# A two-layer graph network on one core: x[dst] gathered into nine buffers instead of two, with non-closing edges skipped, and two small VectorE operations fewer per pass of the last stage

## The chip, the cores and the metric

One Trainium2 chip, one of its cores. The metric is the device time of one execution in microseconds, as the median of several runs. "Column" below means one element along the free dimension of a tile of 128 partitions.

## The reference, cut to what matters

100,000 nodes with 128 features, 25,000 edges sorted by destination, fp32. The first layer is a softmax-weighted sum of source rows per destination node, added to x and normalised. The second is a per-destination product of messages, a small matrix product, added and normalised again.

```
gathered = x[src]
scores   = gathered @ W0
w        = softmax of scores within each dst
x        = layernorm(x + segment_sum(w * gathered, dst))        # layer 1
bf       = ssp(ssp(exp(-F*(dist - mu)**2) @ W1 + b1) @ W2 + b2)
msg      = x[src] * edge_attr * bf * cutoff(dist)
node_h   = segment_prod(msg, dst)                               # 1 for a node without edges
out      = layernorm(x + ssp(node_h @ W3 + b3))                 # layer 2
```

Most nodes have no incoming edge. For them both layers are a dense function of x alone. Among the 25,000 drawn destinations 20,189 are different, so 19.2% of the edges do not close a node (are not the last edge of their destination).

## The kernel before, in words

Edges are laid in NT = 196 tiles of 128 edges, in NQ = 49 quads of four tiles. Nodes are laid in NO = 98 octets of 1024 rows (512 KB).

- **Setup** (0 to 35 us): tables and parameters are loaded, VectorE makes index tables and constants in one serial chain of operations (`ch.link`, `ch.settle`: each waits for the one ahead). `find_setup` releases the TensorE part that finds, for each source, its row among the closing edges; `const_ready` (line 649) starts the dense work.
- **A1** (steps i = 0 to 48): octet i gets its dense treatment (bn_stats and statistics on VectorE, squares and output scaling on ScalarE, copies into PSUM on TensorE), while quad i is compared with the sources (`compare_sources`, `use_found`) and its scores are made (`scores`). GpSimd gathers x[src] (`gather_sources`, one indirect DMA for each tile of 128 rows) into the resident array G.
- **Softmax** (about 299 to 319 us): a serial chain of 98-partition operations on VectorE, ScalarE and TensorE.
- **A2** (steps i = 49 to 99): octets 49 to 97 are treated as before. Beside it, quad q = i - 49 is weighted (`weigh`, line 829), transposed, summed by a scan (`running_sum`, line 824) and transposed back; at i = q + 51 `node_sums` (line 838) adds the gathered x[dst] rows `xd` to it and the result U is stored to `node_rows`. GpSimd's `gather_nodes(q)` fetches x[dst] with the index table `xd_idx`, four indirect DMAs per quad, into `xd[q % 2]`. It first waits until `node_sums(q - 2)` has released the buffer. TensorE, ScalarE and SyncE run steps 56 to 91 in a hardware loop of four steps per turn (`sweep4`), the others unrolled; VectorE and GpSimd are unrolled throughout.
- **B** (steps 0 to 52, one quad per step, software pipelined over four steps): GpSimd gathers rows of `node_rows` and scatters finished rows to the output with `out_idx` (a row that closes no node has an index past the bound and is dropped). VectorE does bn_stats of two rows sets (`row_stats`), the variance from them (`variance`, called with 8 and with 4 columns a quantity), factors (`norm_factors`), products, a scan (line 973) and the last statistics (`finish_rows`). ScalarE computes exponentials and logarithms, among them the inverse deviations `brs`.

SyncE issues the dense loads and stores in all stages. The array `work` is one block of memory that each stage cuts up for itself.

Of the kernel before, what the change touches and what calls it, by code (L numbers as in the profile page):

```python
# [4 lines left out]
P = 128  # L5
OCT = 8
QUAD = 4
QE = QUAD * P
# [87 lines left out]
def gnn_kernel(nc, x, src_tiles, dst_tiles, next_tiles, weight_tiles, src_flat, dst_flat, weight_flat, attr,  # L96
# [4 lines left out]
    N, F = x.shape  # L101
# [15 lines left out]
    with ctx:  # L117
# [13 lines left out]
        next_i = sb("next_i", [P, NT], I32)  # L131
        xd_idx = sb("xd_idx", [P, NT], I32)
        out_idx = sb("out_idx", [P, NT], I32)
# [8 lines left out]
        bw = sb("bw", [P, NT])  # L142
        rnode = sb("rnode", [P, NT])
        ident = sb("ident", [P, P])
# [57 lines left out]
        def take2(*free, **kw):  # L202
# [10 lines left out]
        parts = [take(P, dt=BF16).rearrange("p (o c) -> p o c", o=2) for _ in range(2)]  # L213
        statsT = take2(P, dt=BF16)
        srcrow = take2(QE, parts=H, dt=I32)
        ge = [take(QE, dt=F16).rearrange("p (g e) -> p g e", g=2) for _ in range(2)]
        drow_i, dnext_i, prow_i, pnext_i = (take(2, P, parts=H, dt=I32) for _ in range(4))
        dfirst = take(2)
        dcode, dprev, dlow = (take(2, P + 1, parts=H) for _ in range(3))
        dhigh, drest = [take(P + 2, dt=F16).rearrange("p (g e) -> p g e", g=2) for _ in range(2)]  # L220
        arow, bx, RT, xd, U = take2(QE), take2(QUAD, F), take2(QE), take2(QUAD, F), take2(QUAD, F)

        used[0] = 0
# [10 lines left out]
        bst = take2(2 * QUAD, 6)  # L234
        (bsm, bdf, bv2, bdd, bV, bln, brs) = (take2(2 * QUAD) for _ in range(7))
        brc, bnm = take2(QUAD), take2(QUAD)
        yst = take2(QUAD, 6)
        (ysm, ydf, yv2, ydd, yV, yln, yrs, ynm) = (take2(QUAD) for _ in range(8))

# [27 lines left out]
            sem(n) for n in ("soft_dve", "soft_pe", "soft_act", "decay_ready", "decay_stored", "cont_stored"))  # L267
        arow_in, xd_in, u_stored = sem2("arow_in"), sem2("xd_in"), sem2("u_stored")
        bx_ready, bx_T, scan_done, r_T, u_ready = (sem(n) for n in ("bx_ready", "bx_T", "scan_done", "r_T", "u_ready"))
# [30 lines left out]
        SPLIT_OPS = 7  # L300
        SETUP_OPS = 10
        BVAR_OPS, BV_AT = 13, 13
        PROD_OPS, PROD_AT = 4, 4
        Y_OPS, YV_AT = 14, 14

# [11 lines left out]
        def _(sp):  # L317
# [70 lines left out]
            def store_u(q, s):  # L388
                sp.wait_ge(u_ready, q + 1)
                sp.dma_start(quad_rows(node_rows, q), U[s]).then_inc(u_stored[s], 16)  # L390

            load_sources(0, 0, 0)
            load_dense(2, 2, 0)
# [51 lines left out]
        def _(pool):  # L445
# [16 lines left out]
            def gather_nodes(q):  # L462
                wait_past(pool, u_ready, q - 1)
                wait_past(pool, xd_in[q % 2], 64 * (q // 2))
                for j in range(QUAD):
                    gather(xd[q % 2][:, j, :], x, xd_idx, QUAD * q + j, last_node, xd_in[q % 2])

# [32 lines left out]
        def _(dve):  # L500
# [8 lines left out]
            for padded in (dhigh, drest, dfirst, parts[0], parts[1]):  # L509
                ch.add(v.memset(padded, 0.0))  # L510
            ch.settle()
            assert ch.n == SETUP_OPS
# [45 lines left out]
            dve.wait_ge(tab_in, 16 * 13)  # L558
            ch.add(v.tensor_scalar(xd_idx[:, :], dst_i[:, :], float(N - 1), None, ALU.min))
            ch.add(v.tensor_tensor(tmp_t[:, :], dst_i[:, :], next_i[:, :], ALU.is_equal))  # L560
# [18 lines left out]
            ch.add(v.tensor_copy(dfirst[0:H].unsqueeze(2), drow_i[:, :, 0:1]))  # L579

            ch.settle()
            v.sem_inc(find_setup, 1)
# [250 lines left out]
            def node_sums(q, s, h):  # L833

                dve.wait_ge(r_T, q + 1)
                dve.wait_ge(xd_in[s], 64 * (h + 1))
                wait_past(dve, u_stored[s], 16 * h)
                v.tensor_tensor(U[s], psR[:, :].rearrange("p (a b) -> p a b", b=F), xd[s], ALU.add
                                ).then_inc(u_ready, 1)

            def step_a2(i, s, h):
# [39 lines left out]
                else:  # L881
# [7 lines left out]

            bvar, bmul, prod_c, yc = (Chain(dve, c_bvar, BVAR_OPS), Chain(dve, c_bmul, 3),  # L890
                                      Chain(dve, c_prod, PROD_OPS), Chain(dve, c_y, Y_OPS))

            def variance(c, stat, sm_, df_, v2_, dd_, V_, between):

                c.add(v.tensor_tensor(sm_, stat[:, :, 1], stat[:, :, 4], ALU.add))
                c.add(v.tensor_tensor(df_, stat[:, :, 1], stat[:, :, 4], ALU.subtract))
                c.add(v.tensor_tensor(v2_, stat[:, :, 2], stat[:, :, 5], ALU.add))
                between(1)
                c.settle()
                c.add(v.tensor_tensor(dd_, df_, df_, ALU.mult))  # L900
                between(2)
                c.settle()
                c.add(v.scalar_tensor_tensor(V_, dd_, float(F) / 4, v2_, ALU.mult, ALU.add))  # L903

            def finish_rows(q, s, between):

                dve.wait_ge(c_l3, 3 * q + 3)
                yc.begin(q)
                yc.add(v.scalar_tensor_tensor(t_, Z3[s][:, :], 0.0, l3, ALU.max, ALU.add))  # L909
                between(-1)  # L910
                yc.settle()
                wait_past(dve, row_ready, q - 1)
                for j in range(QUAD):
                    yc.add(v.scalar_tensor_tensor(y[s][:, j, :], node_tiles(q)[:, j, :],  # L914
                                                  rnode[:, bass.ds(QUAD * q + j, 1)], t_[:, j * P:(j + 1) * P],
                                                  ALU.mult, ALU.add))
# [6 lines left out]
                variance(yc, yst[s], ysm[s], ydf[s], yv2[s], ydd[s], yV[s], between)  # L923
                yc.end()

            def norm_factors(q, s, n):

                if n == 0:
                    dve.wait_ge(c_norm_r, 2 * q + 2)
                    wait_past(dve, hn_ready[0], q - 1)  # L930
                    bmul.begin(q)
                    bmul.add(v.tensor_tensor(brc[s], brs[s][:, 0:QUAD], cut[:, bass.ds(QUAD * q, QUAD)], ALU.mult))
                    bmul.add(v.tensor_copy(rnode[:, bass.ds(QUAD * q, QUAD)], brs[s][:, QUAD:2 * QUAD]))
                    return
                bmul.settle()
                bmul.add(v.scalar_tensor_tensor(bnm[s], bsm[s][:, 0:QUAD], -0.5, brc[s], ALU.mult, ALU.mult))
                bmul.end()
# [38 lines left out]
            def row_stats(q, s, h, between):  # L976

                dve.wait_ge(row_in[s], 64 * (h + 1))
                dve.wait_ge(ur_in[s], 16 * (h + 1))
                wait_past(dve, c_bmul, 3 * (q - 1))  # L980
# [7 lines left out]
                variance(bvar, bst[s], bsm[s], bdf[s], bv2[s], bdd[s], bV[s], between)  # L988
                bvar.end()
# [13 lines left out]
            def step_b(i, s, h):  # L1003
# [24 lines left out]
                if live(q4, NQ):  # L1028
                    dve.wait_ge(c_yr, 2 * q4 + 2)
                    v.scalar_tensor_tensor(ynm[s4], ysm[s4], -0.5, yrs[s4], ALU.mult, ALU.mult  # L1030
                                           ).then_inc(ynm_ready, 1)
# [12 lines left out]
        def _(act):  # L1044
# [115 lines left out]
            def step_b(i, s, h):  # L1160
# [19 lines left out]
                if live(q1_, NQ):  # L1180
                    act.wait_ge(c_bmul, 3 * q1_ + 3)
                    wait_past(act, hm_ready, q1_ - 1)
                    for j in range(QUAD // 2):
                        ins = a(hn[s1_][:, j, :], G[:, bass.ds(QUAD * q1_ + j, 1), :], ACT.Identity,
                                bias=bnm[s1_][:, j:j + 1], scale=brc[s1_][:, j:j + 1])
                    ins.then_inc(hn_ready[0], 1)
                if live(i, NQ):
# [5 lines left out]
                    act.wait_ge(c_bvar, BVAR_OPS * i + BV_AT)  # L1193
                    inverse_deviation(norm_c, i, bln[s], brs[s], bV[s], 0)
                    basis_c.settle()
                    basis_c.add(a(e0, e0, ACT.Exp, scale=-float(F)))  # L1196
                    basis_c.end()
                    inverse_deviation(norm_c, i, bln[s], brs[s], bV[s], 1)
                if live(q4, NQ):
# [193 lines left out]
```

## Time and profile before

| what | value |
|---|---|
| median of 3 runs | 1160.91 us (1159.41 to 1161.98) |
| the profiled execution, its own time | 1159.46 us |
| its span | 1157.7 us |
| busy, share of the span: VectorE | 1074.6 us, 93% |
| ScalarE | 976.9 us, 84% |
| GpSimd | 811.4 us, 70% |
| TensorE matmul | 689.8 us, 60% |

The profiled execution took 1.8 us more than its span and lies 1.45 us below the median. Busy shares are means over stages with different limits; the stages are best read apart. In a row of a timeline the columns are the start, the duration, the engine, the line, the operation, out<-in with shapes, the count, and in brackets how long the engine sat idle before it and what ended that.

### The profile page before, as it was taken

How to read it: one execution, taken by the hardware profiler on the slowest of the kernel's cores; microseconds unless marked ns; L12 is line 12 of the kernel's file. 1: busy time of each engine (PE TensorE's matmuls, PEld its weight loads, DVE VectorE, ACT ScalarE, POOL GpSimd, SP SyncE). 2: the span in 40 equal slices, each digit the busy share in tenths (PEclk: the TensorE clock that was granted, in tenths of full speed). 3: DMA queues.
4: the chain of work that ended last, by engine and by line, in shares of the span. 5: the costliest groups of instructions: out<-in, count | busy, mean ns of one | idle time of the engine just before them, and what ended most of it. 6: DMA issues, size and time to landing. Idle time of an engine off the chain costs nothing.

```text
span 1157.7 us, 21481 instructions
## 1 busy us (share of the span) xinstructions
PE 689.8 (60%) x2844; PEld 366.2 (32%) x2913; DVE 1074.6 (93%) x4870; ACT 976.9 (84%) x3781; POOL 811.4 (70%) x788
## 2 busy tenths in 40 slices
PE   0677777777477777777725555555645645555560
PEld 0334333333233333333312232323323323322330
DVE  7999999999789999899938999999999999999993
ACT  1699999999489999899937988898898898898882
POOL 6777767777047777677757677777777777777634
PEclk9999999999799999999966767767677686776765
DMA  5598888888289999999953443444444344344420
GB/s 174 163 289 280 271 281 282 278 286 273 81 289 348 346 341 348 315 327 338 327 165 105 112 122 111 117 133 115 116 136 122 114 135 130 115 129 136 120 70 28
DMA packets 160925, 230.58 MB, mean 199 GB/s; under 512 B 22453, under 2 KB 102844, under 8 KB 160854
## 3 DMA queue, kind: packets, MB, share of 16 engines
q1 hardware_dynamic: 135766, 191.14, 50.3%
q0 software_dynamic: 25088, 38.81, 12.6%
q14 instruction: 65, 0.53, 0.2%
q8 instruction: 6, 0.10, 0.0%
HBM read 165.39 MB, written 77.09 MB: 209 GB/s over the span
## 4 chain that ended last, share of the span: by engine, by line
DVE 39%; issue 23%; POOL 23%; ACT 8%; DMA 5%; PE 1%; DVEq 1%; ACTq 0%; SPq 0%; another core or an unknown queue 0%; POOLq 0%
POOL gathered L451 18%; DVE work L973 5%; POOL work L451 5%; DVE work L914 4%; DVE work L985 4%; DMA work<-in_x,xd_idx 3%; ACT work L1101 3%; DVE work L920 3%; DVE work L984 3%; ACT ajunk L1077 3%; DVE work L1001 3%; DVE work L967 3%; DVE work L909 2%; DVE work L954 2%; DVE work L903 1%
## 5 line engine op out<-in xcount | busy, mean ns | idle before, releaser
L1232 PE MATMUL bank<-work,ident 128*128 128x512 f32 x392 | 220.0, 644 | 102.7 <-ACT work L1101 87.4
L451 POOL DMA_INDIRECT work<-in_x,xd_idx x196 | 197.0, 1005 | 112.1 <-issue 55.1
L451 POOL DMA_INDIRECT gathered<-node_rows,row_idx x196 | 213.9, 1091 | 67.1 <-issue 67.1
L490 POOL DMA_INDIRECT out_dram<-work,out_idx x196 | 194.4, 992 | 88.8 <-issue 57.3
L451 POOL DMA_INDIRECT gathered<-in_x,src_i x196 | 205.9, 1051 | 69.9 <-issue 63.6
L1334 PE MATMUL bank<-work,w2s 128*128 128x512 f32 x98 | 100.7, 1131 | 215.7 <-DVE work L995 215.7
L1101 ACT ACTIVATE work<-bank,work 128x128 f32<-128x128 f32 x784 | 221.6, 417 | 4.2 <-DVE work L668 2.4
L1077 ACT ACTIVATE ajunk<-bank 128x128 f32<-128x128 f32 x784 | 204.6, 290 | 22.3 <-ACT work L1068 13.4
L523 DVE BATCH_NORM_STATS2 work<-work 128x6 f32<-128x128 f32 x784 | 171.9, 278 | 1.9 <-DMA work<-in_x 1.9
L1077 ACT ACTIVATION_READ_ACCUMULATOR ajunk<-bank 128x1 f32 x784 | 173.5, 221 | 0.0
L1232 PEld LDWEIGHTS bank<-work,ident 128*128 128x128 f32 x392 | 63.9, 193 | 164.8 <-ACT work L1101 88.4
L1147 ACT ACTIVATE work<-work,ones 128x512 f32<-128x512 f32 x147 | 105.9, 720 | 1.7
L1338 PE MATMUL bank<-work,w1s 128*128 128x512 f32 x98 | 91.6, 1038 | 17.9 <-ACT work L1196 17.9
L1334 PEld LDWEIGHTS bank<-work,w2s 128*128 128x128 f32 x98 | 24.2, 306 | 228.8 <-DVE work L995 129.2
L1145 ACT ACTIVATE work<-work 128x512 f32<-128x512 f32 x147 | 91.7, 624 | 1.7
L1345 PEld LDWEIGHTS bank<-w3s,work 128*128 128x128 f32 x392 | 73.5, 261 | 34.5 <-issue 31.1
L1203 ACT ACTIVATE work<-work 128x128 f32<-128x128 f32 x196 | 80.2, 480 | 2.2 <-DVE work L1030 2.2
L1345 PE MATMUL bank<-w3s,work 128*128 128x128 f32 x392 | 69.4, 337 | 8.4 <-DVE work L973 4.6
L984 DVE BATCH_NORM_STATS2 work<-gathered 128x6 f32<-128x128 f32 x196 | 54.4, 278 | 12.2 <-DMA gathered<-node_rows,row_idx 12.2
L1141 ACT ACTIVATE work<-bank,b1c 128x512 f32<-128x512 f32 x49 | 33.7, 687 | 35.5 <-DVE work L903 33.4
L713 DVE SCALAR_TENSOR_TENSOR junk<-bank,src_code,iota 128x128 f32<-128x128 f32 x196 | 63.3, 341 | 0.0
L973 DVE TENSOR_TENSOR_SCAN work<-work 128x512 f32<-128x512 f32 x49 | 62.5, 1275 | 0.0
(206 smaller groups left out, 1854.2 us busy)
## 6 DMA issues: line engine op xcount, KB each, us to landing
work<-in_x SPq DMA_DIRECT2D x98, 512.0 KB
out_dram<-work SPq DMA_DIRECT2D x97, 512.0 KB
work<-decay_flat SPq DMA_DIRECT2D x49, 256.0 KB
node_rows<-work SPq DMA_DIRECT2D x49, 256.0 KB, 5.4
work<-in_weight_flat SPq DMA_DIRECT2D x49, 256.0 KB, 4.3
work<-cont_flat SPq DMA_DIRECT2D x49, 256.0 KB, 3.7
work<-in_attr SPq DMA_DIRECT2D x48, 256.0 KB
gathered<-node_rows SPq DMA_DIRECT2D x47, 256.0 KB, 2.9
```

Of the source, the lines that this page charges most:

```text
L451: nc.gpsimd.indirect_dma_start(dst, None, table, bass.IndirectOffsetOnAxis(ap=idx[:, t:t + 1], axis=0), bounds_check=bound, oob_is_err=Fal ...
L490: nc.gpsimd.indirect_dma_start(out, bass.IndirectOffsetOnAxis(ap=out_idx[:, t:t + 1], axis=0), o[s][:, j, :], None, bounds_check=last_node ...
L523: ins = v.bn_stats(st[i // 2 % 2][:, i % 2 * OCT + j, :], xo[i % 4][:, j, :])
L973: prod_c.add(v.tensor_tensor_scan(prod[s], d0, d1, start, ALU.mult, ALU.add))
L1077: qs_c.add(a(ajunk[:, j % 2, :], D[s][j // QUAD][:, (j % QUAD) * P:(j % QUAD + 1) * P], ACT.Square, accum_out=qsum[s][:, j:j + 1]))
L1101: ins = a(oo[s][:, j, :], D[s][b][:, (j % QUAD) * P:(j % QUAD + 1) * P], ACT.Copy, scale=scale[s][:, j:j + 1])
L1145: chain.add(a(l, l, ACT.Exp, scale=-1.0))
L1147: chain.add(a(l, l, ACT.Ln, bias=one))
L1232: mm(D[s][b][:, :], ident[:, :], xo[k][:, QUAD * b:QUAD * (b + 1), :], start=True, stop=False)
L1334: mm(Z2[qs][:, :], w2[:, :], h1, start=True, stop=True).then_inc(z2_done, 1)
L1338: mm(Z1[s][:, :], w1[:, :], e0, start=True, stop=True).then_inc(z1_done, 1)
L1345: ins = mm(Z3[qs][:, j * P:(j + 1) * P], prod[qs][:, j * P:(j + 1) * P], w3[:, :], start=False, stop=(j == QUAD - 1))
```

## The change

Gathers of x[dst]: the table `xd_idx` and the operation that made it are gone; `out_idx` is used, in which an edge that closes no node has an index past the bound, so its row isn't fetched. The buffer `xd` becomes a ring of nine: the two old ones, three over the memory of the tables that setup uses (free after `find_setup`), and four over the buffers of the source search (free once the last `find` of A1 is done). Since rows can now stay unwritten, the nine buffers are zeroed once: six memsets of 512 columns at the start, three ahead of `find_setup`. SyncE waits for the first group before it loads the first sources and the third octet.

In stage B the sum of means and the sum of squares of `variance` become one tensor_tensor over both, with its output's dimensions swapped, in both calls. The inverse deviations of ScalarE go straight to a resident table `rs_all`, so the copy `rnode` is not made any more.

```
-        xd_idx = sb("xd_idx", [P, NT], I32)
-        rnode = sb("rnode", [P, NT])
+        rs_all = sb("rs_all", [P, 2 * NT])
...
+        XD_SETUP, XD_FIND = 2, 5
+        for space, n in ((setup_space, XD_FIND - XD_SETUP), (find_space, 4)):
+            for k in range(n):
+                at_ = space + k * QE
+                xd.append(work[:, at_:at_ + QE].rearrange("p (a b) -> p a b", b=F))
+        XD = len(xd)
...
+            sp.wait_ge(setup_dve, SETUP_OPS)
             load_sources(0, 0, 0)
             load_dense(2, 2, 0)
...
             def gather_nodes(q):
-                wait_past(pool, u_ready, q - 1)
-                wait_past(pool, xd_in[q % 2], 64 * (q // 2))
+                if q == XD_SETUP:
+                    pool.wait_ge(find_setup, 1)
+                if q == XD_FIND:
+                    pool.wait_ge(found, 2 * NQ)
+                wait_past(pool, u_ready, q - XD + 1)
+                wait_past(pool, xd_in[q % XD], 64 * (q // XD))
                 for j in range(QUAD):
-                    gather(xd[q % 2][:, j, :], x, xd_idx, QUAD * q + j, last_node, xd_in[q % 2])
+                    gather(xd[q % XD][:, j, :], x, out_idx, QUAD * q + j, last_node, xd_in[q % XD])
...
+            for k in (*range(XD_SETUP), *range(XD_FIND, XD)):
+                ch.add(v.memset(xd[k], 0.0))
...
-            ch.add(v.tensor_scalar(xd_idx[:, :], dst_i[:, :], float(N - 1), None, ALU.min))
...
+            ch.settle()
+            for k in range(XD_SETUP, XD_FIND):
+                ch.add(v.memset(xd[k], 0.0))
             ch.settle()
             v.sem_inc(find_setup, 1)
...
-                dve.wait_ge(xd_in[s], 64 * (h + 1))
+                dve.wait_ge(xd_in[q % XD], 64 * (q // XD + 1))
...
-                c.add(v.tensor_tensor(sm_, stat[:, :, 1], stat[:, :, 4], ALU.add))
                 c.add(v.tensor_tensor(df_, stat[:, :, 1], stat[:, :, 4], ALU.subtract))
-                c.add(v.tensor_tensor(v2_, stat[:, :, 2], stat[:, :, 5], ALU.add))
+                c.add(v.tensor_tensor(sums.rearrange("p c j -> p j c"), stat[:, :, 1:3], stat[:, :, 4:6], ALU.add))
...
-                    bmul.add(v.tensor_copy(rnode[:, bass.ds(QUAD * q, QUAD)], brs[s][:, QUAD:2 * QUAD]))
...
-                    inverse_deviation(norm_c, i, bln[s], brs[s], bV[s], 0)
+                    inverse_deviation(norm_c, i, bln[s], rs_all[:, bass.ds(2 * QUAD * i, 2 * QUAD)], bV[s], 0)
```

## Rows read from the trace of the kernel before

**Rows 1.** Stages: length, each engine's busy time (instructions), granted clock, DMA share, GB/s.
```profile
60.00:290.00 230.00, 168.08 (x1052) 88.22 (x1071) 229.33 (x1575) 218.12 (x1199) 172.64 (x164) 0.99 0.88 279
290.00:318.00 28.00, 10.74 (x65) 5.93 (x65) 22.02 (x107) 11.31 (x60) 0.00 (x0) 0.72 0.21 79
318.00:590.00 272.00, 201.75 (x814) 100.77 (x834) 244.54 (x963) 251.28 (x1380) 188.65 (x188) 0.98 0.97 326
590.00:1158.00 568.00, 286.56 (x810) 159.73 (x833) 528.36 (x1960) 472.40 (x1029) 408.30 (x392) 0.70 0.39 114
```

**Rows 2.** Waits within 318 to 590 us: total, times, longest.
```profile
POOL work L451 <- DVE work L838: 54.2, 20, 43.8
DVE work L838 <- issue: 6.1, 4, 3.9
```

**Rows 3.** Timeline of ScalarE in A2: one operation that comes once a step.
```profile
346.87 0.31 ACT L1067 ACTIVATE work<-work,ceps 128x8 f32<-128x8 f32 x1
...
357.17 0.31 ACT L1067 ACTIVATE work<-work,ceps 128x8 f32<-128x8 f32 x1
...
432.10 0.31 ACT L1067 ACTIVATE work<-work,ceps 128x8 f32<-128x8 f32 x1
...
453.43 0.31 ACT L1067 ACTIVATE work<-work,ceps 128x8 f32<-128x8 f32 x1
...
553.68 0.31 ACT L1067 ACTIVATE work<-work,ceps 128x8 f32<-128x8 f32 x1
```

**Rows 4.** Timeline of TensorE and VectorE at the end of A2.
```profile
586.12 1.11 PE L1319 MATMUL bank<-ident,work 128*128 128x128 f32 x4 [3.30 <-DVE work L824]
...
588.78 0.69 DVE L838 TENSOR_TENSOR work<-bank,work 128x512 f32<-128x512 f32 x1 [2.72 <-DMA work<-in_x,xd_idx]
```

**Rows 5.** Timeline of VectorE in setup.
```profile
1.18 0.27 DVE L508 MEMSET zero_c<- 98x256 f32 x1
...
4.11 3.19 DVE L523 BATCH_NORM_STATS2 work<-work 128x6 f32<-128x128 f32 x16 [1.94 <-DMA work<-in_x]
7.34 0.21 DVE L535 TENSOR_TENSOR work<-work 128x32 f32<-128x32 f32 x1
...
9.84 0.27 DVE L559 TENSOR_SCALAR xd_idx<-dst_i 128x196 int32<-128x196 int32 x1 [1.56 <-DMA prev_c<-in_dst_flat]
...
16.29 0.43 DVE L583 TENSOR_TENSOR cont_c<-dst_c,prev_c 98x256 f32<-98x256 int32 x1
```

**Rows 6.** One form in A1, from 200 to 276 us, then from 288 to 299 us.
```profile
L695 DVE CAST work<-work 128x64 bf16<-128x64 f32 x8 | 2.5, 311 | 0.0
...
L695 DVE CAST work<-work 128x64 bf16<-128x64 f32 x1 | 0.2, 190 | 0.0
```

**Rows 7.** Timeline of VectorE within one step of B.
```profile
858.70 0.14 DVE L932 TENSOR_TENSOR work<-work,cut 128x4 f32<-128x4 f32 x1
858.76 0.28 DVE L933 COPY rnode<-work 128x4 f32<-128x4 f32 x1
858.83 0.21 DVE L895 TENSOR_TENSOR work<-work 128x4 f32<-128x4 f32 x1
...
859.08 0.16 DVE L936 SCALAR_TENSOR_TENSOR work<-work 128x4 f32<-128x4 f32 x1
...
859.27 0.60 DVE L944 TENSOR_SCALAR work<-gathered,work 128x128 f32<-128x128 f32 x2
...
863.32 0.18 DVE L895 TENSOR_TENSOR work<-work 128x8 f32<-128x8 f32 x1
863.40 0.18 DVE L896 TENSOR_TENSOR work<-work 128x8 f32<-128x8 f32 x1
```

**Rows 8.** Timeline of GpSimd over one step of B.
```profile
858.04 1.01 POOL L490 DMA_INDIRECT out_dram<-work,out_idx  x1 [0.30 <-issue]
...
864.55 1.33 POOL L451 DMA_INDIRECT gathered<-node_rows,row_idx  x1 [0.31 <-issue]
...
868.79 1.01 POOL L490 DMA_INDIRECT out_dram<-work,out_idx  x1 [0.30 <-issue]
```

More of the change, by code:

```diff
@@ L214, in gnn_kernel @@
         statsT = take2(P, dt=BF16)
+        find_space = used[0]
         srcrow = take2(QE, parts=H, dt=I32)
         ge = [take(QE, dt=F16).rearrange("p (g e) -> p g e", g=2) for _ in range(2)]
+        setup_space = used[0]
         drow_i, dnext_i, prow_i, pnext_i = (take(2, P, parts=H, dt=I32) for _ in range(4))
+        dcode, dprev, dlow = (take(2, P + 1, parts=H) for _ in range(3))
         dfirst = take(2)
-        dcode, dprev, dlow = (take(2, P + 1, parts=H) for _ in range(3))
         dhigh, drest = [take(P + 2, dt=F16).rearrange("p (g e) -> p g e", g=2) for _ in range(2)]
         arow, bx, RT, xd, U = take2(QE), take2(QUAD, F), take2(QE), take2(QUAD, F), take2(QUAD, F)
+        XD_SETUP, XD_FIND = 2, 5
[4 more added lines that the diff above has]
+        XD = len(xd)
+        assert setup_space + (XD_FIND - XD_SETUP) * QE <= setup_space + 8 * P + 6 * (P + 1)
         used[0] = 0
@@ L234, in gnn_kernel @@
         bst = take2(2 * QUAD, 6)
-        (bsm, bdf, bv2, bdd, bV, bln, brs) = (take2(2 * QUAD) for _ in range(7))
+        (bdf, bdd, bV, bln) = (take2(2 * QUAD) for _ in range(4))
+        bsv, ysv = take2(2, 2 * QUAD), take2(2, QUAD)
         brc, bnm = take2(QUAD), take2(QUAD)
         yst = take2(QUAD, 6)
-        (ysm, ydf, yv2, ydd, yV, yln, yrs, ynm) = (take2(QUAD) for _ in range(8))
+        (ydf, ydd, yV, yln, yrs, ynm) = (take2(QUAD) for _ in range(6))
         banks = [ctx.enter_context(nc.psum_tensor(f"bank{i}", [P, 512], F32)) for i in range(8)]
@@ L267, in gnn_kernel @@
             sem(n) for n in ("soft_dve", "soft_pe", "soft_act", "decay_ready", "decay_stored", "cont_stored"))
-        arow_in, xd_in, u_stored = sem2("arow_in"), sem2("xd_in"), sem2("u_stored")
+        arow_in, xd_in, u_stored = sem2("arow_in"), [sem(f"xd_in_{k}") for k in range(XD)], sem2("u_stored")
         bx_ready, bx_T, scan_done, r_T, u_ready = (sem(n) for n in ("bx_ready", "bx_T", "scan_done", "r_T", "u_ready"))
@@ L300, in gnn_kernel @@
         SPLIT_OPS = 7
-        SETUP_OPS = 10
-        BVAR_OPS, BV_AT = 13, 13
+        SETUP_OPS = 16
+        BVAR_OPS, BV_AT = 12, 12
         PROD_OPS, PROD_AT = 4, 4
-        Y_OPS, YV_AT = 14, 14
+        Y_OPS, YV_AT = 13, 13
         A1 = (0, 4, NQ // 4 * 4, NQ)
@@ L835, in node_sums @@
                 dve.wait_ge(r_T, q + 1)
-                dve.wait_ge(xd_in[s], 64 * (h + 1))
+                dve.wait_ge(xd_in[q % XD], 64 * (q // XD + 1))
                 wait_past(dve, u_stored[s], 16 * h)
-                v.tensor_tensor(U[s], psR[:, :].rearrange("p (a b) -> p a b", b=F), xd[s], ALU.add
+                v.tensor_tensor(U[s], psR[:, :].rearrange("p (a b) -> p a b", b=F), xd[q % XD], ALU.add
                                 ).then_inc(u_ready, 1)
@@ L888, in _, with variance @@
             dve.wait_ge(a_stored, 1)
-            bvar, bmul, prod_c, yc = (Chain(dve, c_bvar, BVAR_OPS), Chain(dve, c_bmul, 3),
+            bvar, bmul, prod_c, yc = (Chain(dve, c_bvar, BVAR_OPS), Chain(dve, c_bmul, 2),
                                       Chain(dve, c_prod, PROD_OPS), Chain(dve, c_y, Y_OPS))
-            def variance(c, stat, sm_, df_, v2_, dd_, V_, between):
-                c.add(v.tensor_tensor(sm_, stat[:, :, 1], stat[:, :, 4], ALU.add))
+            def variance(c, stat, sums, df_, dd_, V_, between):
                 c.add(v.tensor_tensor(df_, stat[:, :, 1], stat[:, :, 4], ALU.subtract))
-                c.add(v.tensor_tensor(v2_, stat[:, :, 2], stat[:, :, 5], ALU.add))
+                c.add(v.tensor_tensor(sums.rearrange("p c j -> p j c"), stat[:, :, 1:3], stat[:, :, 4:6], ALU.add))
                 between(1)
@@ L902, in variance @@
                 c.settle()
-                c.add(v.scalar_tensor_tensor(V_, dd_, float(F) / 4, v2_, ALU.mult, ALU.add))
+                c.add(v.scalar_tensor_tensor(V_, dd_, float(F) / 4, sums[:, 1, :], ALU.mult, ALU.add))
             def finish_rows(q, s, between):
@@ L914, in finish_rows @@
                     yc.add(v.scalar_tensor_tensor(y[s][:, j, :], node_tiles(q)[:, j, :],
-                                                  rnode[:, bass.ds(QUAD * q + j, 1)], t_[:, j * P:(j + 1) * P],
+                                                  rs_all[:, bass.ds(2 * QUAD * q + QUAD + j, 1)], t_[:, j * P:(j + 1) * P],
                                                   ALU.mult, ALU.add))
@@ L922, in finish_rows @@
                 yc.settle()
-                variance(yc, yst[s], ysm[s], ydf[s], yv2[s], ydd[s], yV[s], between)
+                variance(yc, yst[s], ysv[s], ydf[s], ydd[s], yV[s], between)
                 yc.end()
@@ L931, in norm_factors @@
                     bmul.begin(q)
-                    bmul.add(v.tensor_tensor(brc[s], brs[s][:, 0:QUAD], cut[:, bass.ds(QUAD * q, QUAD)], ALU.mult))
-                    bmul.add(v.tensor_copy(rnode[:, bass.ds(QUAD * q, QUAD)], brs[s][:, QUAD:2 * QUAD]))
+                    bmul.add(v.tensor_tensor(brc[s], rs_all[:, bass.ds(2 * QUAD * q, QUAD)], cut[:, bass.ds(QUAD * q, QUAD)], ALU.mult))
                     return
                 bmul.settle()
-                bmul.add(v.scalar_tensor_tensor(bnm[s], bsm[s][:, 0:QUAD], -0.5, brc[s], ALU.mult, ALU.mult))
+                bmul.add(v.scalar_tensor_tensor(bnm[s], bsv[s][:, 0, 0:QUAD], -0.5, brc[s], ALU.mult, ALU.mult))
                 bmul.end()
@@ L979, in row_stats @@
                 dve.wait_ge(ur_in[s], 16 * (h + 1))
-                wait_past(dve, c_bmul, 3 * (q - 1))
+                wait_past(dve, c_bmul, 2 * (q - 1))
                 wait_past(dve, c_norm_r, 2 * (q - 1))
@@ L987, in row_stats @@
                 bvar.settle()
-                variance(bvar, bst[s], bsm[s], bdf[s], bv2[s], bdd[s], bV[s], between)
+                variance(bvar, bst[s], bsv[s], bdf[s], bdd[s], bV[s], between)
                 bvar.end()
@@ L1029, in step_b @@
                     dve.wait_ge(c_yr, 2 * q4 + 2)
-                    v.scalar_tensor_tensor(ynm[s4], ysm[s4], -0.5, yrs[s4], ALU.mult, ALU.mult
+                    v.scalar_tensor_tensor(ynm[s4], ysv[s4][:, 0, :], -0.5, yrs[s4], ALU.mult, ALU.mult
                                            ).then_inc(ynm_ready, 1)
@@ L1180, in step_b @@
                 if live(q1_, NQ):
-                    act.wait_ge(c_bmul, 3 * q1_ + 3)
+                    act.wait_ge(c_bmul, 2 * q1_ + 2)
                     wait_past(act, hm_ready, q1_ - 1)
@@ L1197, in step_b @@
                     basis_c.end()
-                    inverse_deviation(norm_c, i, bln[s], brs[s], bV[s], 1)
+                    inverse_deviation(norm_c, i, bln[s], rs_all[:, bass.ds(2 * QUAD * i, 2 * QUAD)], bV[s], 1)
                 if live(q4, NQ):
```

## The prediction

> **What bounds the kernel now.** I cut the span at the stages and read the busy time of each engine in each [rows 1]. In A1 VectorE is busy for 229.33 of 230 us: it is the bound. In the softmax section nobody is full; it is a serial chain, and DMA and GpSimd rest. In A2 three engines are near full: ScalarE 251.28 of 272 us, VectorE 244.54, and the DMA engines at 0.97, with GpSimd behind at 188.65 of busy time. So A2 can't be read from shares, and the waits decide. In B VectorE is busy for 528.36 of 568 us with no gaps in its steady part; GpSimd has 408.30 us.
>
> Next I read who waits for whom in A2 [rows 2]. GpSimd waited 54.2 us for `node_sums` to free a buffer, 43.8 us of them in one piece: it had filled both buffers by 287 us and then sat until the first U at 330 us. That is the idle time which nine buffers use. In return VectorE waited 6.1 us ahead of `node_sums` with no releaser named, 3.9 us of it once, just after a pause of GpSimd's queue. The only thing that line 838 needs from GpSimd is x[dst], so I read these as late gathers.
>
> Last I read how fast A2 runs when GpSimd is not late. ScalarE has one line 1067 a step. Between 432.10 and 453.43 lie four steps: 21.33 us, 5.333 a step, ScalarE back to back [rows 3]. The unrolled steps outside the hardware loop take 10.30 us for two, from 346.87 to 357.17 [rows 3]. The 36 steps of the loop go from 357.17 to 553.68: 196.51 us, where 36 x 5.333 is 192.0 [rows 3]. The excess is **4.5 us**, and that is all that late gathers cost inside the stage.
>
> **The change part by part, A2.** With the ring GpSimd can go on after quad 1: three quads at once, four more when the last search of A1 is over (about 299 us). A quad is four gathers of 1.00 us plus 0.30 us between them, 5.2 us. From 287 us that is done by about 324 us, ahead of the first use at 330 us. From then on it runs nine quads ahead, 48 us of cover, at 5.2 us a quad against a step of 5.333. Its pause of 4.5 us is covered too. So the 4.5 us of the loop go. What is late next is ScalarE, and nothing of its work changes, so I gain no more than that; below, the bound is nothing, above, it is all 6.1 us of waits [rows 2].
>
> At the end of A2 the last `node_sums` starts at 588.78 after 2.72 us of waiting for its gather. Its other input, the transposes of TensorE, ends at 586.12 + 1.11 = 587.23 [rows 4]. The gain is 588.78 - 587.27 = **1.5 us**, and it is a full one: the store of U, the start of B's gathers and B hang on it one after another. Skipped rows take 19.2% off one of six transfers of a step (the gather is 256 KB of about 1.8 MB), some 3% of the traffic. I value it at nothing, since no wait for a DMA other than x[dst] stands in this stage; it costs GpSimd no less, as the scatters with the same skipping table take 1.01 us apiece in B [rows 8], like the gathers.
>
> **Setup.** Six memsets of 128x512 stand ahead of the first bn_stats. The nearest row is a memset of 98x256: 0.27 us [rows 5]. Twice the columns: at least 0.27 and at most 0.54 us; I take 0.5, as the cost grows with columns. Six are 3.0 us. VectorE idles 1.94 us there for its first octet and 1.56 us again at 9.84 for the tables, 3.5 us in all [rows 5]. The delay of the statistics is about 1.1 us, and the second idle time swallows it: cost nothing, margin 0.4 us. SyncE's new wait ends at about 5 us, and the load behind it was issued at 12.8 us: nothing. The three memsets ahead of `find_setup` stand ahead of line 583 at 16.29, in the serial chain that ends in `const_ready` at 35 us, and A1 then is VectorE's: 3 x 0.5 = 1.5 us in full. The removed line 559 gives back 0.2 of its 0.27 us [rows 5]. Net **+1.3 us** (ends: +0.6 and +1.6).
>
> The Trainium skill (VectorE: DVE Perf Modes, Zero memsets can be issued as uint32) says that a memset takes one cycle per element. The row of 0.27 us for 256 columns agrees with it at 0.96 GHz; by the rule the three would be 1.6 us and the sum 0.1 us worse.
>
> **Contention of the early gathers.** GpSimd now works from 287 to 324 us, where it rested. The cast of line 695 takes 311 ns with GpSimd gathering and 190 ns without [rows 6]: 0.12 us for such an operation. The last two steps of A1, which GpSimd did not accompany so far, have a few casts and copies of this kind: 0.25 us. In the softmax section some eleven copies and tensor_scalars could pay up to 0.12 us each, 1.3 us at most; the two-input operations of A1 show no such stretch, so I take 0.35 us. Together **+0.6 us**.
>
> **B.** The gaps matter here, so I count from start to start. In the `variance` of 8 columns the three operations start 0.08 us apart, the first two at 863.32 and 863.40 [rows 7], and the product behind them is ready to go. One goes; the merged one has 16 columns instead of 8, worth 0.01 us (32 columns last 0.21 us [rows 5] against 0.18 us for 8 [rows 7]). Gain 0.075 us. In the 4-column part line 932 starts at 858.70, the copy at 858.76, line 895 at 858.83, line 936 at 859.08 and line 944 at 859.27 [rows 7]. The first subtraction can't start earlier without the copy, as it needs the last bn_stats (ended 858.77). But one operation of 0.08 us goes ahead of line 936, which also waited for the copy's end at 859.04: line 944 moves from 859.27 to about 859.19. Gain 0.08 us. A step gets 0.155 us shorter, 10.745 to 10.59. About 45 steady steps give 7.0 us, the ramps 0.3: **-7.3 us**. Bounds: below, 0.10 us a step, 4.7 us; above, until another engine is the bound. That is GpSimd: eight operations in 868.79 - 858.04 = 10.75 us, one of them stretched to 1.33 us from 1.0 [rows 8]. It keeps VectorE's pace to 0.01 us over forty steps though it has no wait, and VectorE runs the same steps when GpSimd gathers no more, so VectorE leads and GpSimd has 0.31 us of slack. Cap: 0.31 us a step, 14.6 us.
>
> **Sum.** -4.5 - 1.5 + 1.3 + 0.6 - 7.3 = **-11.4 us** against the profiled execution's own 1159.46, giving 1148.1; this execution stands 1.45 us below the median, so 1149.5 for the median.
>
> **The rivals.**
>
> *A2 keeps its pace.* For it: DMA at 0.97 with 326 GB/s [rows 1]; the gathers may have been late because the engines were full, and their load is only moved. Against: unrolled steps ran at 5.15 us with the same transfers [rows 3]. Then only the 4.5 us are missing: 1154.0.
>
> *B gains up to GpSimd's cap.* For it: the copy lasts 0.28 us and line 895 behind it 0.21 where its neighbours last 0.16 [rows 7], so the copy may hold up more than I count. Against: the starts. 7.3 us more: 1142.2.
>
> *VectorE isn't what B waits for.* Then the removed operations turn into waits for ScalarE (472.40 us busy of 568 [rows 1]): no 7.3 us: 1156.8. Against: VectorE shows no gaps.
>
> *Slower: the early gathers block the softmax chain.* The place is 299 to 319 us, now free of GpSimd [rows 1]. Some 15 two-input operations and scans stand there in series. If each waited out a gather of 1.0 us, that is 15 us instead of my 0.35, and the sum is +3.3: 1164.2. It decides from 0.8 us each on. The trace speaks against: no more than 0.12 us on the most affected form [rows 6]. This is what the Trainium skill (SBUF — State Buffer, SBUF: two separate sides) would make of it: GpSimd and VectorE share a port pair as an exclusive lock, held for the whole instruction, and operations with two SBUF inputs or in a 2-port mode are the ones that block. The trace doesn't agree with the full length of the lock for indirect DMAs.
>
> **How the numbers follow.** Forecast 0.60, A2 keeps its pace 0.17, B to the cap 0.10, B gains nothing 0.07, slower 0.06. Within 0.2% is 2.3 us, about what a measurement of this kernel can tell from no change. The first three are faster; of the fourth, with upper costs of setup, half falls within 0.2%. That gives faster 0.90, same 0.04, slower 0.06. Range: down to 1144, which takes part of the way to the cap, and up to 1157, which holds both the lost A2 and the lost B; what is left out is most of the cap and the slower case, under 0.2.
>
> **What would show it.** In the new profile: GpSimd busy between 287 and 324 us; no wait of line 838 for x[dst]; 36 loop steps in 192 us; the last line 838 within 0.1 us of the transposes; line 649's consumers at 36.3 instead of 35.0; scans of B 10.59 us apart. I am wrong if ScalarE steps stay at 5.46, if the softmax section grows by more than 1.5 us, or if the scans of B come at 10.7 or at 10.44.

## The result and the profile after

The changed kernel takes 1149.26 us (median of 4, 1148.62 to 1150.18) against 1161.44 us in the runs beside it: ratio 0.9899, 95% interval 0.9882 to 0.9916. That is 12.2 us less; 1149.5 and 11.4 us less were forecast. The span of the profiled execution fell from 1157.7 to 1147.5 us, by 10.2 us.

First the stages of the kernel after, as in [rows 1]; A2 now ends near 586 us.

```profile
60.00:290.00 230.00, 169.69 (x1038) 87.35 (x1058) 229.47 (x1570) 216.09 (x1186) 175.91 (x170) 0.99 0.86 277
290.00:318.00 28.00, 11.89 (x81) 6.72 (x79) 22.46 (x121) 14.18 (x75) 20.38 (x20) 0.75 0.40 120
318.00:586.00 268.00, 201.01 (x814) 99.99 (x836) 246.57 (x966) 250.02 (x1380) 163.82 (x164) 0.98 0.94 320
586.00:1147.00 561.00, 285.33 (x810) 159.26 (x833) 521.22 (x1813) 470.58 (x1029) 403.87 (x392) 0.71 0.41 116
```

The fifth number in each row is GpSimd's: 20.38 us of work now stand beside the end of A1 and the softmax, where there was nothing, and 25 us have left A2. Where the rest of the 10.2 us comes from is found by laying marks of the two profiles side by side, each the start of one VectorE line:

| stretch | before | after | difference | forecast |
|---|---|---|---|---|
| start to first comparison of A1 | 35.06 | 36.38 | +1.3 | +1.3 |
| A1, to the first softmax copy | 267.97 | 269.19 | +1.2 | +0.25 |
| softmax, to the copy of its weights | 15.24 | 15.25 | 0.0 | +0.35 |
| A2, first copy of weights to last `weigh` | 258.97 | 253.44 | -5.5 | -4.5 |
| last `weigh` to last `node_sums` | 11.54 | 9.56 | -2.0 | -1.5 |
| last `node_sums` to first bn_stats of B | 12.91 | 14.37 | +1.5 | 0 |
| B to the end of the span | 555.96 | 549.31 | -6.7 | -7.3 |

**Setup.** VectorE at the start and ahead of `find_setup`, and its first comparison of A1:

```profile
2.08 3.19 DVE L528 MEMSET work<- 128x512 f32 x6
5.33 0.28 DVE L541 BATCH_NORM_STATS2 work<-work 128x6 f32<-128x128 f32 x1
...
16.42 1.57 DVE L600 MEMSET work<- 128x512 f32 x3 [0.17 <-DVE work L596]
...
36.38 0.95 DVE L723 TENSOR_SCALAR work<-work 98x512 f16<-98x512 int32 x2
```

Three memsets take 1.57 us. The six before them moved bn_stats from 4.11 [rows 5] to 5.33, and the wait for the tables took that up.

**A2.** ScalarE at both ends of its hardware loop, the same 36 steps as in [rows 3]; then GpSimd's wait for line 858 (the old 838) between 318 and 586 us; no wait of line 858 for a gather is in the list; then the end of A2:

```profile
359.36 0.31 ACT L1085 ACTIVATE work<-work,ceps 128x8 f32<-128x8 f32 x1
...
550.75 0.31 ACT L1085 ACTIVATE work<-work,ceps 128x8 f32<-128x8 f32 x1
```

```profile
POOL work L463 <- DVE work L858: 19.6, 19, 10.0
```

```profile
583.12 0.66 PE L1337 MATMUL bank<-ident,work 128*128 128x128 f32 x4 [3.30 <-DVE work L844]
...
583.82 0.69 DVE L858 TENSOR_TENSOR work<-bank,work 128x512 f32<-128x512 f32 x1 [0.75 <-PE bank L1337]
...
584.15 0.34 SPq L363 DMA_DIRECT2D out_dram<-work  x1
584.54 0.39 SPq L401 DMA_DIRECT2D node_rows<-work  x1
...
588.94 0.99 POOL L463 DMA_INDIRECT gathered<-node_rows,row_idx  x1 [43.56 <-SPq L418]
591.41 0.99 POOL L463 DMA_INDIRECT gathered<-node_rows,row_idx  x1 [1.48 <-issue]
```

The loop takes 191.39 us, ScalarE's own 5.32 us a step. What went out of it stood nearly all in one place. In the kernel before, GpSimd paused for 4.51 us ahead of a gather, and two steps of ScalarE behind that took 8.77 and 5.97 us, where 5.75 and 5.02 are the rule for their places in the turn:

```profile
475.20 1.00 POOL L451 DMA_INDIRECT work<-in_x,xd_idx  x1 [4.51 <-issue]
```

```profile
479.79 0.43 ACT L1067 ACTIVATE work<-work,ceps 128x8 f32<-128x8 f32 x1
...
488.56 0.31 ACT L1067 ACTIVATE work<-work,ceps 128x8 f32<-128x8 f32 x1
...
494.53 0.40 ACT L1067 ACTIVATE work<-work,ceps 128x8 f32<-128x8 f32 x1
```

That is 4.0 us of the loop's excess. The kernel after has no such pause.

VectorE waits for no gather of x[dst] any more, not even the last; it waits for TensorE. GpSimd now waits for VectorE once in two quads, which costs nothing. But the last U is stored at 584.54 and B's first gather comes at 588.94, 4.4 us later. Before, it was 3.4 us, and the last dense store was ahead of the last U by 2.4 us:

```profile
587.14 0.34 SPq L352 DMA_DIRECT2D out_dram<-work  x1
589.50 0.39 SPq L390 DMA_DIRECT2D node_rows<-work  x1
...
592.91 1.00 POOL L451 DMA_INDIRECT gathered<-node_rows,row_idx  x1 [7.60 <-issue]
```

Now it is ahead by 0.4 us, and both share the gate to B: SyncE opens it when all dense stores and all stores of U have landed. A further 1.48 us pause of GpSimd stands ahead of its second gather.

**B.** VectorE in one step, where [rows 7] has the old one (the sum now has 8 columns, or 16 in the larger call); below, the same 16-column place in a step at the end, when GpSimd gathers no more; then GpSimd over one step, as in [rows 8]:

```profile
852.33 0.14 DVE L951 TENSOR_TENSOR work<-rs_all,cut 128x4 f32<-128x4 f32 x1
852.44 0.17 DVE L915 TENSOR_TENSOR work<-work 128x4 f32<-128x4 f32 x1
852.53 0.17 DVE L916 TENSOR_TENSOR work<-work 128x8 f32<-128x8 f32 x1
852.60 0.15 DVE L954 SCALAR_TENSOR_TENSOR work<-work 128x4 f32<-128x4 f32 x1
...
856.87 0.22 DVE L915 TENSOR_TENSOR work<-work 128x8 f32<-128x8 f32 x1
857.01 0.17 DVE L916 TENSOR_TENSOR work<-work 128x16 f32<-128x16 f32 x1
857.09 0.68 DVE L985 TENSOR_TENSOR work<-work 128x512 f32<-128x512 f32 x1
...
1100.98 0.16 DVE L915 TENSOR_TENSOR work<-work 128x8 f32<-128x8 f32 x1
1101.06 0.18 DVE L916 TENSOR_TENSOR work<-work 128x16 f32<-128x16 f32 x1
1101.14 0.68 DVE L985 TENSOR_TENSOR work<-work 128x512 f32<-128x512 f32 x1
```

```profile
851.66 1.01 POOL L506 DMA_INDIRECT out_dram<-work,out_idx  x1 [0.30 <-issue]
...
858.24 1.15 POOL L463 DMA_INDIRECT gathered<-node_rows,row_idx  x1 [0.31 <-issue]
...
862.29 1.01 POOL L506 DMA_INDIRECT out_dram<-work,out_idx  x1 [0.31 <-issue]
```

From line 951 to 954 it is now 0.27 us, where 932 to 936 were 0.38. At the 16-column place the first subtraction lasts 0.22 instead of 0.16 us and pushes the rest by 0.06. Scans are 10.62 us apart, forecast 10.59. GpSimd's stretched gather shrank from 1.33 to 1.15 us: it follows VectorE's pace, as read.

### The profile page after: what moved, and what is told of

It reads as the page before. It is cut to its first block, busy times and chain, and to the rows that moved or that the text cites. A ratio compares the mean times of both kernels' runs of the same rounds, so it can differ in the third digit from the quotient of the medians.

```text
span 1147.5 us, 21377 instructions
## 1 busy us (share of the span) xinstructions
PE 688.6 (60%) x2844; PEld 364.3 (32%) x2913; DVE 1072.6 (93%) x4731; ACT 974.2 (85%) x3781; POOL 805.9 (70%) x788
## 4 chain that ended last, share of the span: by engine, by line
POOL 30%; DVE 23%; ACT 21%; issue 20%; PE 3%; DMA 1%; SPq 1%; ACTq 1%; DVEq 0%; POOLq 0%; another core or an unknown queue 0%
POOL out_dram L506 17%; POOL gathered L463 13%; ACT work L1119 9%; ACT ajunk L1095 8%; DVE work L541 6%; DVE junk L733 4%; DVE junk L745 2%; DVE work L723 2%; PE bank L1250 1%; ACT work L1086 1%; ACT work L1085 1%; ACT work L1102 1%; DVE work L844 0%; DVE tile L737 0%; DVE work L681 0%
## 5 line engine op out<-in xcount | busy, mean ns | idle before, releaser
L463 POOL DMA_INDIRECT gathered<-node_rows,row_idx x196 | 206.0, 1051 | 104.2 <-issue 60.7
L506 POOL DMA_INDIRECT out_dram<-work,out_idx x196 | 197.8, 1009 | 85.9 <-issue 57.3
L463 POOL DMA_INDIRECT work<-in_x,out_idx x196 | 197.4, 1007 | 75.1 <-issue 53.7
L844 DVE TENSOR_TENSOR_SCAN work<-work,bank 128x512 f32<-128x512 f32 x49 | 62.0, 1266 | 0.0
```

The costliest lines, as they stand in the source:

```text
L463: nc.gpsimd.indirect_dma_start(dst, None, table, bass.IndirectOffsetOnAxis(ap=idx[:, t:t + 1], axis=0), bounds_check=bound, oob_is_err=Fal ...
L506: nc.gpsimd.indirect_dma_start(out, bass.IndirectOffsetOnAxis(ap=out_idx[:, t:t + 1], axis=0), o[s][:, j, :], None, bounds_check=last_node ...
```

## The experiments

All ratios are to the kernel before, on the same chip, with 95% intervals.

**1. The ring alone** (stage B as before).

```
-                c.add(v.tensor_tensor(sums.rearrange("p c j -> p j c"), stat[:, :, 1:3], stat[:, :, 4:6], ALU.add))
+                c.add(v.tensor_tensor(sm_, stat[:, :, 1], stat[:, :, 4], ALU.add))
+                c.add(v.tensor_tensor(v2_, stat[:, :, 2], stat[:, :, 5], ALU.add))
...
+                    bmul.add(v.tensor_copy(rnode[:, bass.ds(QUAD * q, QUAD)], brs[s][:, QUAD:2 * QUAD]))
```

> The ring of nine with skipping and its memsets, stage B as before. My sum: -4.5 in the loop of A2, -1.5 at its end, +1.3 setup, +0.6 contention, so -4.1 us against before, ratio 0.9965. What the two profiles show of these parts (+1.3, +1.2 within A1, -5.5, -2.0, +1.5 at the gate to B) gives -3.5 us. If the early gathers only moved DMA load, the loop keeps 5.46 us a step and the kernel is 0 to 1 us slower. Scans of B 10.745 us apart.

Measured: 1155.3 us, ratio 0.9949 (0.9934 to 0.9963), 6.0 us less. More than the 4.1 of the sum: its loop of A2 and the wait for the last gather are gone as forecast, and the first stages cost no more than in the changed kernel.

**2. Stage B alone** (two buffers, old table).

```
+                c.add(v.tensor_tensor(sums.rearrange("p c j -> p j c"), stat[:, :, 1:3], stat[:, :, 4:6], ALU.add))
...
-                    bmul.add(v.tensor_copy(rnode[:, bass.ds(QUAD * q, QUAD)], brs[s][:, QUAD:2 * QUAD]))
```

> Only stage B changed, two buffers and the index table as before. My sum: -7.3 us, ratio 0.9937; by the profile after, where scans of B come 10.62 us apart, -6.6 us, ratio 0.9943. If B were bound by ScalarE, no change. If the parts add up, this one and the ring alone together give the whole change, -10 to -12 us.

Measured: 1155.34 us, ratio 0.9949 (0.9934 to 0.9963), 6.0 us less; scans 10.627 us apart. The two halves add up to 12.0 us, the whole gave 12.2: they don't hinder each other.

**3. Nine buffers, every row fetched, nothing zeroed.**

```
-            for k in (*range(XD_SETUP), *range(XD_FIND, XD)):
-                ch.add(v.memset(xd[k], 0.0))
...
-                    gather(xd[q % XD][:, j, :], x, out_idx, QUAD * q + j, last_node, xd_in[q % XD])
+                    gather(xd[q % XD][:, j, :], x, xd_idx, QUAD * q + j, last_node, xd_in[q % XD])
```

> The whole change without the skipping: nine buffers, every row fetched with the old index table, so nothing is zeroed and SyncE doesn't wait. If the skipped rows are worth nothing in time, the three memsets in the setup chain come off and the old table comes back: A1 starts 1.3 us earlier, and the kernel is 1.3 us faster than the changed one, ratio to before 0.989. If the DMA engines bound A2, the 19% more gathered rows cost 0.15 us a step, 5 us in the loop, and it is slower than the changed one by 4 us.

Measured: 1147.44 us, ratio 0.988 (0.9863 to 0.9898), 1.8 us under the changed kernel. A1 starts at 35.18; ScalarE's steps in A2 are as even as with skipping, and no `node_sums` waits for a gather. Behind a ring the skipping is worth nothing. A1 starts 1.2 us earlier without the memsets, as forecast.

**4. Six buffers.**

```
-        XD_SETUP, XD_FIND = 2, 5
+        XD_SETUP, XD_FIND = 2, 2
...
-            for k in range(XD_SETUP, XD_FIND):
-                ch.add(v.memset(xd[k], 0.0))
```

> The whole change with six buffers: the three over the setup tables are left out, and with them the three memsets in the setup chain; GpSimd rests from quad 2 on until the search of A1 is over. Cover in A2 is six quads, 32 us, against a pause of 2 to 5 us: the loop stays at 192 us. Setup 1.5 us earlier, and the 0.5 us that the end of A1 lost to the early gathers come back: 1.5 to 2 us faster than the changed kernel, 1147.5. The rival, that nine buffers are needed, would show in waits of node_sums for x[dst].

Measured: 1147.37 us, ratio 0.9882 (0.9864 to 0.99). The time is as expected, and `node_sums` waits for no gather; but of the two reasons the early gathers are not one, as experiment 6 shows.

**5. Skipping alone**, two buffers.

```
-                    gather(xd[q % 2][:, j, :], x, xd_idx, QUAD * q + j, last_node, xd_in[q % 2])
+                    gather(xd[q % 2][:, j, :], x, out_idx, QUAD * q + j, last_node, xd_in[q % 2])
```

> The kernel before with one edit: x[dst] is fetched with the table that drops rows of non-closing edges, into the same two buffers (zeroed once at the very start, while VectorE waits for its first octet). Buffers as before, DMA load as in the changed kernel. My theory, the buffers do it and the load nothing: the loop of A2 stays at 5.44 to 5.46 us a step and the time within 0.5 us of before, ratio 0.9995 to 1.0. Rival, the lighter DMA load did part of it: 2 us or more faster, node_sums waiting less for x[dst].

Measured: 1158.99 us, ratio 0.9987 (0.9975 to 1.0), about 2 us less, at the edge of what the runs can tell. Its waits in A2:

```profile
DVE work L838 <- issue: 3.4, 1, 3.4
DVE work L838 <- DMA work<-in_x,out_idx: 2.5, 2, 2.0
```

Before there were four waits of the first kind, 6.1 us [rows 2], and a last one of 2.72 us [rows 4]. The one behind GpSimd's pause stayed. That the small ones are gone is no mark of the lighter gathers: experiments 7 and 11 fetch every row into two buffers and have only the one behind the pause too, 3.90 and 4.17 us. What sets this kernel apart from the four others with two buffers is the wait for the last gather, 2.00 us against 2.72 to 3.05. My theory said at most 0.5 us, the rival 2 us. The median is with the rival, but the interval, 0 to 2.9 us, holds both: for a kernel without the ring it stays open.

**6. No gathers beside the end of A1 and the softmax.**

```
-                if q == XD_FIND:
+                if q == XD_SETUP:
                     pool.wait_ge(found, 2 * NQ)
+                    pool.wait_ge(sums_ready, 1)
```

> The changed kernel, but GpSimd starts quad 2 of x[dst] only when the softmax is over (about 320 us): no gathers beside the end of A1 and the softmax. Two quads are then fetched ahead and the ring can fill only as fast as ScalarE's steps allow. If the early gathers cost the end of A1 0.5 us and the softmax nothing: 0.5 us earlier there. In A2 GpSimd gains 0.1 us a step on ScalarE, so it gets ahead only slowly and its pause of some 4.5 us is not covered: up to 3 us lost. Sum 0 to 3 us slower than the changed kernel. If it is faster, the cost of the early gathers is larger than I read.

Measured: 1149.01 us, ratio 0.99 (0.9885 to 0.9915), the changed kernel's time. GpSimd's first gather after quads 0 and 1, and the first and last copy of the softmax, in this kernel; then the same two copies in the changed kernel:

```profile
322.12 1.00 POOL L463 DMA_INDIRECT work<-in_x,out_idx  x1 [38.38 <-DVEq L833]
```

```profile
305.57 0.42 DVE L789 COPY score_c<-bank 98x256 f32<-98x256 f32 x1 [0.93 <-PE bank L1306]
...
320.83 0.43 DVE L831 COPY bw<-bank 128x98 f32<-128x98 f32 x2 [0.68 <-PE bank L1319]
```

```profile
305.57 0.42 DVE L788 COPY score_c<-bank 98x256 f32<-98x256 f32 x1 [0.92 <-PE bank L1305]
...
320.82 0.43 DVE L830 COPY bw<-bank 128x98 f32<-128x98 f32 x2 [0.68 <-PE bank L1318]
```

Identical to 0.01 us, with gathers and without. In the changed kernel 12 gathers of GpSimd, its fifth number, stand in this stretch:

```profile
305.57:320.82 15.25, 3.22 (x15) 2.11 (x16) 10.08 (x23) 2.78 (x10) 11.65 (x12) 0.50 0.12 30
```

The early gathers disturb neither stage, and so they don't cause the longer A1 either. The loss in A2 didn't come: GpSimd starts A2 with only two quads fetched, and yet it doesn't pause, `node_sums` waits for no gather, and the loop takes 191.40 us.

**7. The copy alone removed.**

```
-                    bmul.add(v.tensor_copy(rnode[:, bass.ds(QUAD * q, QUAD)], brs[s][:, QUAD:2 * QUAD]))
```

> The kernel before with one edit: the copy rnode is gone (ScalarE writes the resident table), the two sums stay apart. By the start times the copy itself costs the chain 0.02 us a step, so 0 to 1 us faster, ratio 0.999 to 1.0, and the merged sum gives the rest. Rival, that the copy waits for GpSimd and holds back what follows: 0.12 us a step, 5 us faster, ratio 0.9955.

Measured: 1159.9 us, ratio 0.9996 (0.9986 to 1.0006): no change that can be told. Scans are 10.73 us apart (mean of 35 steps), 0.02 less than before, as counted. The merged sum gives the other 0.10.

**8. Six buffers, every row fetched, nothing zeroed** (the edits of 3 and 4 together).

> Both economies: six buffers, every row fetched with the old table, nothing zeroed. Against the changed kernel: no memsets (-1.3 us in setup), no early gathers beside A1 (-0.5 us); the six buffers are enough. 1147.3, like the two versions that have one economy each, as both take off the same memsets: 12 to 14 us faster than before, ratio 0.988. If more DMA load made the cover of six too thin, 1 us slower than that.

Measured: 1147.35 us, ratio 0.9886 (0.9872 to 0.9901). As expected; the economies of 3 and 4 are one and the same.

**9. Three buffers**, otherwise as 8.

```
-        for space, n in ((setup_space, XD_FIND - XD_SETUP), (find_space, 4)):
+        for space, n in ((setup_space, XD_FIND - XD_SETUP), (find_space, 1)):
```

> As the plain ring of six, but with three buffers. If what A2 needs is to take the wait for the buffer out of GpSimd's loop (a gather may start one step sooner), three do nearly all of it: loop of A2 at 5.33 us a step, 1147 to 1148, ratio 0.989. If the depth is needed to cover a pause of GpSimd of 4.5 us, part of the pause comes back: 1148.5 to 1150. If many buffers are needed against a slow DMA, node_sums waits again all over the stage: 1151.

Measured: 1147.72 us, ratio 0.9881 (0.9865 to 0.9897). VectorE's waits of line 852 (`node_sums`) in A2, the only one in the list:

```profile
DVE work L852 <- PE bank L1331: 0.7, 1, 0.7
```

One more buffer does it all. Nor is there a pause to cover: GpSimd's pause of 4.0 to 4.7 us, ending between 473 and 478 us, is in all five two-buffer kernels (before, 2, 5, 7, 11) and in none with three or more. It stands each time ahead of the same gather, the 310th of the kernel. Ahead of that gather this kernel has 0.54 us, where 0.30 is usual:

```profile
466.47 1.00 POOL L463 DMA_INDIRECT work<-in_x,xd_idx  x1 [0.54 <-issue]
```

**10. A quarter of the scatters.**

```
-                    for j in range(QUAD):
+                    for j in range(1):
                         t = QUAD * k + j
```

> The changed kernel, but of the four scatters of each quad in stage B only the first is issued, so three quarters of the layer-2 rows aren't written. GpSimd then rests for 4 us of every step. If the 10.62 us between scans are VectorE's own 10.57 plus 0.05 us of contention with GpSimd, scans come at 10.57. If VectorE isn't disturbed, they stay at 10.62; if GpSimd was the bound, they drop well below 10.5.

Measured, a single run: 1140.17 us, with the scatters' own time at the end of the kernel missing too. Its scans and GpSimd's idle time:

```profile
859.62 1.27 DVE L991 TENSOR_TENSOR_SCAN work<-work 128x512 f32<-128x512 f32 x1
...
870.18 1.27 DVE L991 TENSOR_TENSOR_SCAN work<-work 128x512 f32<-128x512 f32 x1
```

```profile
861.14 1.14 POOL L506 DMA_INDIRECT out_dram<-work,out_idx  x1 [3.72 <-ACT work L1221]
```

GpSimd rests 3.72 us a step and the step is 10.56 us, so GpSimd isn't the bound of B; VectorE is. The last 0.05 us of its 10.62 come from what GpSimd does beside it: the 16-column place, from its first operation to the next 512-column one, takes 0.167 us here, against 0.220 in the changed kernel (medians over the steady steps). Whether its instructions or their transfers do it was not taken apart.

**11. Three memsets and nothing else.**

```
             ch.settle()
+            for dead in (bx[0], U[0], U[1]):
+                ch.add(v.memset(dead, 0.0))
+            ch.settle()
```

> The kernel before with three memsets of 128x512 ahead of find_setup (into buffers that nothing has used yet) and nothing else. By my price A1 starts 1.5 us later and the whole is 1.5 us slower, ratio 1.0013. A rival: a later start also lengthens A1, as in the changed kernel where A1 took 1.2 us longer; then 2.5 us and more.

Measured: 1161.64 us, ratio 1.0003 (0.9988 to 1.0017). Inconclusive: the interval holds 0, 1.5 and nearly 2 us. Its profile has A1 starting at 37.20 us. Its A1 lasts 268.35 us, 0.4 more than before, so the rival's 1.2 us don't show. The better evidence on the start is the set of all profiles: A1 starts at 36.4 to 36.5 us in the four others with the memsets in the chain (after, 1, 6, 10) and at 34.8 to 35.7 us in the eight without.

## Why the prediction was right, and where it was off

**The loop of A2** was forecast by its floor, ScalarE at 5.333 us a step, 192.0 us for 36 steps. It came to 191.39: -5.1 where -4.5 was said. About 0.4 us of that is not the ring's: in this execution, as in experiment 6, each of ScalarE's steps is some 0.01 us shorter. The six other kernels with a ring take 191.8 us, -4.7. Reading the stage's pace where GpSimd was not late gave the size; the waits summed to 6.1 us.

**The mechanism in it** was half right. That a third buffer brings the whole gain is shown by experiment 9. "Its pause of 4.5 us is covered too" was wrong: the pause is not covered but absent, with only three buffers, and in experiment 6, which starts A2 with only two quads fetched. Nearly all that the loop lost is this one pause: in experiments 7 and 11, two buffers, it takes 195.6 and 195.9 us, and the two steps behind the pause account for 3.9 and 4.1 us over the 191.8. So no run shows that a deeper ring covers a pause, as no kernel with a ring had one. Where buffers were short without any pause is the end of A2: all five kernels with two buffers wait 2.0 to 3.1 us there for the last gather, the eight others not at all. What causes the pause, and why a third buffer removes it, stays open; that it stands ahead of one and the same gather points at the place in GpSimd's code as much as at the buffers. The value of nothing for the lighter DMA load holds behind a ring (experiment 3) and is open for two buffers (experiment 5).

**The end of A2**: 2.0 us where 1.5 was said, as TensorE's transposes took 0.66 us instead of 1.11. "The gain is a full one" failed. Of the work behind the last `node_sums` I followed only the store of U; the last dense store, 2.4 us ahead of it before, was next in line. 1.0 us more passed between the last U's store and the first gather, and a 1.48 us pause of GpSimd followed. That the dense store holds the gate is read from the thirteen profiles, which agree: with two buffers it goes out 1.6 to 2.7 us ahead of the last U, and the first gather follows the U by 3.4 us; with a ring it is ahead by only 0.4 to 0.9 us, and the first gather follows the dense store by 4.5 to 4.8 us. That is 1.0 of the 1.5 us. The pause of 1.48 us is in the five kernels with nine buffers and in no other; but from the first gather to the first bn_stats the thirteen take 8.6 to 9.8 us with no order by that pause, so the other 0.5 us lie within a spread.

**Setup** came out at its number: +1.3 us, with 0.52 us a memset for the 0.5 taken and the first six hidden. The starts of A1 without the three memsets spread by 0.9 us, so a hit to 0.1 us is in part luck.

**Contention of the early gathers**, +0.6 us, was the wrong cause. The softmax lost 0.01 us. The price was misread: 311 ns is a mean of eight casts and 190 ns a single one. In A2 of the same profile, beside GpSimd's gathers, the same cast takes 173 to 205 ns in 23 of 24 cases, so the 178 to 435 ns of A1 aren't owed to gathers alone. One cast beside the early gathers did take 321 ns, 194 in experiment 6; it lengthened nothing that the marks show. A1 took 1.2 us longer, but in experiment 6 it does so without early gathers (302.25 - 36.48 us to the last scores, against 302.28 - 36.38). Over the thirteen profiles A1 lasts from 267.8 to 268.4 us to the first softmax copy with two buffers and from 268.1 to 269.2 with a ring. The cause is open; part of it is a spread of single executions to be reckoned with when profiles are compared.

**B**: -6.7 in the profile and -6.0 by experiment 2, where -7.3 was said. At the 4-column place a step gained 0.10 us where 0.08 was said (from 0.378 to 0.276 us between its two ends, medians over the steady steps). At the 16-column place it gained 0.03 where 0.075 was said (0.247 to 0.220): without GpSimd's full work beside it the place takes 0.167 us, the forecast gain, and this 0.05 us was not in the sum. The kernel before took 0.247 us there with gathers and without, so the stretch came with the change; why is open. The reading of start times, not durations, is confirmed by experiment 7: a copy of 0.28 us was worth 0.02 us.

The misses (-1.0 A2, -0.5 end, +1.5 gate, +1.0 A1, -0.35 softmax, +0.6 B) nearly cancel to the 1.2 us between the forecast 11.4 and the profile's 10.2. That 1149.5 met the measured 1149.26 so closely is luck: the terms missed by up to 1.5 us each, and the 1.45 us added for the profiled execution of the kernel before had no counterpart after, where the profiled execution stands at the median. Profile to profile the gain is 10.2 us, median to median 12.2.

**The rivals.** "A2 keeps its pace" fell with the loop. "B up to GpSimd's cap" fell with experiment 7. "VectorE isn't what B waits for" fell with 2 and 10. The slower one, blocked softmax, fell with experiment 6. The Trainium skill (SBUF — State Buffer, SBUF: two separate sides) has two-input VectorE operations wait for a whole GpSimd instruction that reads SBUF; the softmax chain, with many such operations, lost 0.01 us beside 12 gathers of GpSimd, so this trace doesn't bear that out for them, and in B the stretch is 0.06 us on one operation of a step.

Better than both kernels are the versions of experiments 3, 4, 8 and 9, at 1147.4 to 1147.7 us. With three buffers and every row fetched, nothing needs zeroing.

## What to carry to other kernels

To price a stall, find the stage's pace where the late partner is not late, and multiply: that gave 4.5 us where 4.7 to 5.1 were measured, and the sum of the waits was 6.1. When a wait at the end of a stage goes, follow every transfer behind the barrier, not only the one that was last. And try the smallest ring first: the cost of clearing memory for a deeper one can be all that the depth brings.

## What the runs showed of the hardware that was not expected

- A 4-column copy of 0.28 us, behind which others overlap, was worth 0.02 us a step on VectorE (experiment 7). Merging two additions was worth 0.07 us where they have 4 columns (0.350 to 0.276) and 0.08 where they have 8 (0.247 to 0.167 us in the last steps, where GpSimd gathers no more).
- GpSimd paused for 4.0 to 4.7 us, ending between 473 and 478 us, in five of five kernels with two buffers, with no releaser in the profile, and in none of the eight with three, six or nine. It comes ahead of the 310th gather. Three of the five (2, 7, 11) have a smaller one, 0.4 to 1.2 us, ahead of the 226th, and the kernels with nine buffers have theirs of 1.48 us ahead of the 394th: the three places lie 84 gathers apart. A pause of 2.3 to 5.1 us in A1, ending between 161 and 165 us, is in all thirteen, ahead of the 114th. No run shows the cause.
- GpSimd and VectorE kept one period in B (10.62 us, and 10.75 before) though neither waited for the other in the list of waits; relieved of three scatters, GpSimd waited 3.72 us a step and VectorE gained 0.05.
